# Linear attention with a mixture of experts: the opening of the first batch in another order

**Trace summary.** The page is one execution under the profiler, slowest core; times in us unless marked ns, Lnnn a source line. Parts: engine busy times, 40 slices in busy tenths (PEclk is TensorE's granted clock), DMA queues, the critical chain, the costliest instruction groups (busy, mean ns, idle before and its releaser), DMA issues.

```text
span 464.5 us, 8129 instructions
## 1 busy us (share of the span) xinstructions
PE 434.1 (93%) x2608; PEld 343.4 (74%) x2608; DVE 302.6 (65%) x899; ACT 272.0 (59%) x530; POOL 162.1 (35%) x164
## 2 busy tenths in 40 slices
PE   2999999999999999999999998999999999999940
PEld 2776776776676676676676675599999999999930
DVE  3574865975975975976976999565642222246784
ACT  2664655665665665675566563477555555555672
POOL 2101101121421431431331333177776555555550
PEclk9899999999999999999999999999999999999985
DMA  8920000000000000000000000878897977799433
GB/s 225 335 80 0 3 0 1 0 13 12 25 17 7 25 18 7 23 20 7 23 20 7 23 23 27 264 249 246 257 275 222 318 232 226 242 345 297 149 118 114
DMA packets 34442, 52.19 MB, mean 112 GB/s; under 512 B 4943, under 2 KB 24788, under 8 KB 34272
## 3 DMA queue, kind: packets, MB, share of 16 engines
q1 hardware_dynamic: 25136, 40.72, 29.2%
q0 software_dynamic: 4544, 8.54, 5.2%
q10 hardware_dynamic: 4720, 2.42, 1.8%
HBM read 39.82 MB, written 12.75 MB: 113 GB/s over the span
## 4 chain that ended last, share of the span: by engine, by line
PE 89%; DVE 4%; DMA 3%; ACT 1%; issue 1%; ACTq 1%; POOL 0%; POOLq 0%; SPq 0%; DVEq 0%
PE psA L640 15%; PE psO L532 12%; PE psG L649 9%; PE psA L434 6%; PE psA L436 6%; PE psA L435 6%; PE psS L649 6%; PE psA L511 6%; PE psG L554 3%; PE psG L523 3%; PE psG L434 3%; PE psG L435 3%; PE psA L579 3%; PE psG L436 3%; DMA bf_col<-bf 2%; PE psS L470 1%
## 5 line engine op out<-in xcount | busy, mean ns | idle before, releaser
L390 POOL DMA_INDIRECT expert_rows<-rows,pos x64 | 62.4, 975 | 114.3 <-DVE pos L1023 92.5
L415 POOL DMA_INDIRECT expert_results<-q_act,kT x56 | 55.2, 986 | 37.2 <-DVE q_act L1140 25.2
L668 ACT ACTIVATE kT<-psA,bf_col 128x512 f32<-128x512 f32 x64 | 43.9, 686 | 37.3 <-PE psA L436 36.9
L532 PE MATMUL psO<-qn,mixed 128*128 128x512 f32 x128 | 65.5, 598 | 0.0
L668 ACT ACTIVATE q_act<-psA,bf_col 128x512 f32<-128x512 f32 x64 | 43.9, 689 | 26.3 <-PE psA L436 26.2
L1054 DVE TENSOR_TENSOR qn<-q_act,psG 128x512 f32<-128x512 f32 x64 | 42.8, 681 | 5.3 <-PE psG L523 5.3
L819 DVE TENSOR_TENSOR k_lo<-psA,k_hi 128x512 fp32r<-128x512 f32 x64 | 43.6, 684 | 2.6 <-ACT k_hi L668 2.0
L511 PEld LDWEIGHTS psA<-cst,kT 128*128 128x128 f32 x256 | 30.9, 140 | 15.0 <-ACT kT L668 7.1
L434 PE MATMUL psA<-xT_hi,wk_hi 128*128 128x512 f32 x64 | 41.4, 647 | 0.0
L793 ACT ACTIVATE q_act<-psA,xT_raw 128x256 f32<-128x256 f32 x84 | 34.5, 471 | 10.7 <-PE psA L640 10.1
L511 PE MATMUL psA<-cst,kT 128*128 128x128 f32 x256 | 38.7, 274 | 1.7 <-DVE k_lo L819 1.4
(11 more groups left out here) (180 smaller groups left out, 900.5 us busy)
## 6 DMA issues: line engine op xcount, KB each, us to landing
xT_raw<-w SPq DMA_DIRECT2D x21, 578.0 KB
x_raw<-w SPq DMA_DIRECT2D x18, 578.0 KB, 5.0
kT<-expert_rows SPq DMA_DIRECT2D x28, 132.0 KB, 4.3
x<-expert_results SPq DMA_DIRECT2D x4, 512.0 KB, 6.0
xT_raw<-xT SPq DMA_DIRECT2D x1, 1792.0 KB, 10.7
q_act<-wqkvT SPq DMA_DIRECT2D x3, 512.0 KB, 8.0
rn<-expert_rows SPq DMA_DIRECT2D x11, 132.0 KB, 3.7
expert_rows<-zeros SPq DMA_DIRECT2D x9, 132.0 KB, 15.7
```

Of the source, the lines that this page charges most:

```text
L390: pool.indirect_dma_start(xs, bass.IndirectOffsetOnAxis(ap=pos_2[o % 2][:, j, k:k + 1], axis=0), rows_2[o % 2][:, j, k, :], None).then_inc ...
L415: pool.indirect_dma_start(ys, bass.IndirectOffsetOnAxis(ap=xrow[r][:, c, D:D + 1].bitcast(I32), axis=0), yrow[u][:, c, :], None, bounds_ch ...
L532: mm(psO[:, :], mixed[:, c, :], qn[:, c % 4, :], start=c == 0, stop=c == CH - 1).then_inc(o_pe, 1)
L668: return act.activation(out_, in_, func, **kw)
```

**Starting point.**

| what | value |
|---|---|
| time, median of 3 runs | 467.92 us (465.9 to 468.39) |
| the profiled execution: time, span | 466.31 us, 464.5 us |
| TensorE busy | 434.1 us (93% of the span) |
| VectorE busy, ScalarE busy | 302.6 us (65%), 272.0 us (59%) |
| fold of the key weights, TensorE | begins at 5.90 us, takes 3.39 us |
| the constants `in_small` (last `bf_col`), landed | about 11.6 us |
| first matmul of keys | 15.10 us |
| cast to `x_hi`, ScalarE | begins at 16.97 us, takes 0.63 us |
| TensorE busy from 17.20 to 25.40 us | 7.74 of 8.20 us |
| VectorE busy from 17.20 to 25.40 us | 6.95 of 8.20 us |

**Task.**

```python
def fmap(t): return relu(t @ W_f + b_f)          # per head of 64
q, k, v = split(x @ W_qkv)                       # x: 8 x 512 x 128, 16 heads
q, k = fmap(q), fmap(k)
out = (q @ (k.T @ v)) / (q @ k.sum(tokens) + 1e-6)
x = layernorm(x + out @ W_out + b_out)
p = top2(softmax(x @ gate_w.T))                  # 8 experts, 2 per token
x = layernorm(x + sum(p * expert_mlp(x)))        # 128 -> 512 -> 128, gelu
```

**Modification.** Ten f32 products of zeros (128x128) stand on TensorE ahead of the fold of the keys. The fold of the queries goes from there to behind `turn_keys(2)` of batch 0; its high part is taken on ScalarE after `key_hi(4)` and its rest on VectorE after `key_lo(5)`. VectorE takes the low parts of the key weights ahead of its casts of the constants, so that they no longer stand behind `in_c`. The gate's mean (one product into `psS`) goes to the start of `fold_values`; `gwc`, which reads it, goes behind `key_lo(7)` on VectorE, and `fold_values` waits for `gwc_ready` ahead of its third product, which writes `psS` again.

```diff
--- before.py
+++ after.py
@@ -436,25 +436,31 @@
                 return mm(outp, a_lo, b_hi, start=False, stop=stop)
 
 
+            pe.wait_ge(zero_ready, 1)
+            for _ in range(10):
+                mm(psS[:, 0:P], zeros[:, 0, 0:P], zeros[:, 0, 0:P], start=True, stop=True)
             pe.wait_ge(in_fold, 48)
             for c in range(CH):
                 last = mm(psA[:, 1, c * P:(c + 1) * P], wqkvT_sb[:, CH + c, :], wfd[:, :], start=True, stop=True)
                 if c % 4 == 3:
                     last.then_inc(fold_pe, 1)
-            pe.wait_ge(in_c, 16)
-            pe.wait_ge(in_small, 64)
-            mm(psS[:, 0:E], con("ones"), gw[:, :], start=True, stop=True).then_inc(mean_pe, 1)
-            pe.wait_ge(in_fold_q, 16)
-            for c in range(CH):
-                last = mm(psG[:, c // 4, c % 4 * P:(c % 4 + 1) * P], wqkvT_sb[:, c, :], wfd[:, :], start=True, stop=True)
-            last.then_inc(fold_pe, 1)
+
+            def fold_queries():
+
+                pe.wait_ge(in_fold_q, 16)
+                for c in range(CH):
+                    last = mm(psG[:, c // 4, c % 4 * P:(c % 4 + 1) * P], wqkvT_sb[:, c, :], wfd[:, :], start=True, stop=True)
+                last.then_inc(fold_pe, 1)
 
             def fold_values():
 
+                pe.wait_ge(in_small, 64)
+                mm(psS[:, 0:E], con("ones"), gw[:, :], start=True, stop=True).then_inc(mean_pe, 1)
                 pe.wait_ge(in_fold_v, 48)
                 pe.wait_ge(cast, 6)
-                pe.wait_ge(gwc_ready, 1)
                 for cc in range(CH):
+                    if cc == 2:
+                        pe.wait_ge(gwc_ready, 1)
                     if cc == 4:
                         pe.wait_ge(fold_lo, 3)
                     last = mm((psO, psS, psG[:, 0, :], psG[:, 1, :])[cc // 2][:, cc % 2 * 256:(cc % 2 + 1) * 256],
@@ -500,6 +506,8 @@
                     pe.wait_ge(kT_done, CH * b + c + 1)
                     if c == 0 and prev:
                         pe.wait_ge(m_first, b)
+                    if c == 0 and b == 0:
+                        pe.wait_ge(in_c, 16)
                     if c == 1 and prev:
                         pe.wait_ge(m_second, b)
                     if c == 1 and b == 0:
@@ -592,6 +600,8 @@
                         spread_norm(c + 1)
                     if cur:
                         turn_keys(c)
+                    if b == 0 and c == 2:
+                        fold_queries()
                     if prev and c:
                         output(c - 1)
                 if old:
@@ -680,10 +690,10 @@
             act.activation(warm[:, 0:1], zeros[:, 0, 0:1], ACT.Copy).then_inc(warmed, 1)
             act.wait_ge(in_x0, 16)
             hi(xT_hi[:, :], xT_raw[:, 0:S]).then_inc(xT_h, 1)
-            for i, (to, src) in enumerate(((wk_hi[:, 0:512], psA[:, 1, 0:512]), (wk_hi[:, 512:], psA[:, 1, 512:]),
-                                           (wq_hi[:, :], psG[:, :, :].rearrange("p a s -> p (a s)")))):
+            for i in range(2):
                 act.wait_ge(fold_pe, i + 1)
-                hi(to, src).then_inc(fold_hi, 1)
+                hi(wk_hi[:, i * 512:(i + 1) * 512], psA[:, 1, i * 512:(i + 1) * 512]).then_inc(fold_hi, 1)
+            act.wait_ge(in_small, 64)
 
             def exponents(o):
                 act.wait_ge(route, ROUTE_STEPS * o + TOP_AT)
@@ -739,6 +749,9 @@
                         key(c + 1)
                     if cur:
                         key_hi(c)
+                    if b == 0 and c == 4:
+                        act.wait_ge(fold_pe, 3)
+                        hi(wq_hi[:, :], psG[:, :, :].rearrange("p a s -> p (a s)")).then_inc(fold_hi, 1)
                     if old and c == 3:
                         exponents(o)
                     if old and c == 6:
@@ -843,19 +856,14 @@
             for t_ in (*run, *run_e, taken, jump):
                 dve.memset(t_[:, :], 0.0).then_inc(cleared_row, 1)
             dve.wait_ge(cleared_row, 6)
+            for i in range(2):
+                dve.wait_ge(fold_hi, i + 1)
+                at_ = slice(i * 512, (i + 1) * 512)
+                lo(wk_lo[:, at_], psA[:, 1, at_], wk_hi[:, at_]).then_inc(fold_lo, 1)
             dve.wait_ge(in_c, 16)
             dve.tensor_copy(ones_b[:, :], con("ones")).then_inc(cast, 1)
             dve.tensor_copy(tri_b[:, :], con("tri")).then_inc(cast, 1)
             dve.tensor_copy(base[:, :], con("first")).then_inc(cast, 1)
-
-            folded = [(wk_hi[:, 0:512], wk_lo[:, 0:512], psA[:, 1, 0:512]), (wk_hi[:, 512:], wk_lo[:, 512:], psA[:, 1, 512:]),
-                      (wq_hi[:, :], wq_lo[:, :], psG[:, :, :].rearrange("p a s -> p (a s)"))]
-            for i, (h_, l_, src) in enumerate(folded):
-                dve.wait_ge(fold_hi, i + 1)
-                lo(l_, src, h_).then_inc(fold_lo, 1)
-            dve.wait_ge(mean_pe, 1)
-            dve.wait_ge(in_small, 64)
-            dve.scalar_tensor_tensor(gwc[:, :], psS[:, 0:E], -1.0 / D, gw[:, :], ALU.mult, ALU.add).then_inc(gwc_ready, 1)
 
             first_ = con("first", 1)
             tb = Steps(dve, tab_step, 0)
@@ -1083,9 +1091,15 @@
                         router.mark()
                     if old and c == 5:
                         router.weigh()
+                    if b == 0 and c == 6:
+                        dve.wait_ge(fold_hi, 3)
+                        lo(wq_lo[:, :], psG[:, :, :].rearrange("p a s -> p (a s)"), wq_hi[:, :]).then_inc(fold_lo, 1)
                 if cur:
                     key_lo(CH - 1)
                 if b == 0:
+                    dve.wait_ge(mean_pe, 1)
+                    dve.wait_ge(in_small, 64)
+                    dve.scalar_tensor_tensor(gwc[:, :], psS[:, 0:E], -1.0 / D, gw[:, :], ALU.mult, ALU.add).then_inc(gwc_ready, 1)
                     for i, src in enumerate((psO[:, :], psS[:, :], psG[:, 0, :], psG[:, 1, :])):
                         dve.wait_ge(fold_pe, 4 + i)
                         dve.tensor_copy(vo[:, i * 512:(i + 1) * 512], src).then_inc(fold_lo, 1)
```

**Outcome.** Slower: a run takes 1.1% more time than it did.

The change makes the kernel slower: 472.45 us (median of 10, 470.23 to 473.86) against 467.1 us for the kernel before (median of 10; the 467.92 us given ahead is the median of the first three of these), a ratio of 1.0109 with a 95% interval of 1.0086 to 1.0133. The profiled execution took 473.47 us; its span is 471.7 us against 464.5 us, 7.2 us more. The medians lie 5.35 us apart: the profile after is one of the slower executions of its kernel, the profile before one of the faster.

A forecast was written before the change was run, and what follows sets the result against it. Transfers, TensorE, then VectorE bound the opening, and TensorE from the queries on. 1.3 us gained at `key(1)`, less 1.4 and 1.2 among the keys and the `gwc` wait, put queries 2.5 us later: 470.6 us, range 467.8 to 473.0.

The forecast's parts named there:

- The gain at the front stops at `x_raw`: Opening: ScalarE waits to cast `x_raw`, landing at 15.56 us; `key(1)` starts near 16.2 instead of 17.49, leaving 1.3 us.
- The work put among the keys costs about 2.6 us, and `gwc` comes behind it: Batch 0 keys: query fold adds 1.4 us net, its rest 1.2 on VectorE; keys end at 29.9, `gwc` at 30.15 us.
- From the third value product, into `psS`, to the first query 2.40 us: End of the value fold: 2.40 us to the first query as before, so queries start near 32.6 us.
- TensorE's clock: up to 1.5 us more, if it falls ahead of `key(1)`: Idle time before `key(1)`: if TensorE's clock falls there, up to 1.5 us more are lost.
- Nothing behind gives it back: From the first query on: TensorE sets the pace, so the queries' 2.5 us later start is not recovered.
- The way to the other side: `x_raw` earlier, 467.0 us: Opening: `x_raw` lands nearly with the constants, keys move up 3.3 us more, time 467.0 us; no separate chance given.

**Why the prediction was right, and where it was wrong.**

The direction and the range were right: forecast 470.6 us within 467.8 to 473.0, measured 472.45 us. The size was not: a loss of 2.7 us was forecast and 5.35 us were measured. That 472.45 us still lies inside the range is partly luck, since the forecast was added to a time before of 467.92 us, 0.8 us above the median of ten. The main cause of the loss is that the change took the fold of the queries (and the gate's mean) out of time in which the keys wait for transfers in any case and put it into the chain of the first keys, which could hardly start sooner because `key(1)` (the second chunk's step on ScalarE) stands behind the cast that needs the transfer of `x_raw`. Two numbers show it. With the fold of the queries and its two parts alone put back ahead of the keys, the kernel took 467.74 us, 0.3% over before instead of 1.1%. With the fold left where the change put it and only the cast of `x_raw` moved behind the keys, it took 465.66 us, 0.2% under before.

Point by point:

- *The gain at the front stops at `x_raw`.* Right, and even less was left than forecast. `key(1)` was forecast for 16.2 us; it started at 16.90 and 17.44 us in two profiles, 17.49 before. The transfer took 7.4 and 8.1 us (7.3 forecast), but it was issued at 8.97 and 8.79 us instead of 8.26: the issue of the two transfers of `x<-wout` ahead of it on the same queue took 5.67 and 5.55 us instead of 4.94. Why that took longer was not tested; over all eight profiles the transfer was issued between 8.18 and 9.95 us.
- *The work put among the keys costs about 2.6 us, and `gwc` comes behind it.* Right where the clock is full. With products of zeros put into TensorE's idle stretches, 13.7 us passed from the start of `key(1)` (17.40) to the end of `gwc` (31.12); before, 11.07 us passed from `key(1)` to the last key part. That is 2.65 us more, with 0.16 us of `gwc` in it.
- *From the third value product, into `psS`, to the first query 2.40 us.* Right at the full clock (2.51 us in the kernel with the products of zeros), wrong in the first profile after (4.19 us).
- *TensorE's clock: up to 1.5 us more, if it falls ahead of `key(1)`.* This is the step that failed, by its size: the 1.5 us were worked out from no row and stood outside the sum. The clock fell there in both profiles (0.53 and 0.56 of full speed in the 6 us behind), and in one of them a second time among the value products (0.59), which was not foreseen. From the start of `key(1)` to the first query it took 20.51 and 18.45 us. With the idle stretches filled by products of zeros, no wait shortened and the clock full, it took 16.28 us, against 16.4 us in the forecast (from 16.2 to 32.6 us). So the clock took about 4.2 and 2.2 us in those two executions, both slower than the median of their group of runs. In the times it is 0.2 to 0.4% of the kernel (ratios of 1.0109 and 1.0091 against 1.0070), with intervals that overlap.
- *Nothing behind gives it back.* Right: first query 7.30 us later, span 7.2 us longer. In all eight profiles, those of the experiments included, 434.1 to 434.6 us passed from the start of the first query to the end of the span.
- *The way to the other side: `x_raw` earlier, 467.0 us* (470.6 less 3.3 us is 467.3). The condition did not occur. With the cast of `x_raw` moved behind the keys, which takes the same wait away by another road, the time was 465.66 us.

The ten products of zeros ahead of the first fold are neither gain nor loss that could be measured: without them the time was 473.17 us (ratio 1.0133 against 1.0109, intervals overlapping), and `key(1)` waited for the same transfer.

What is not settled: the parts do not add. Putting back the gate's mean and `gwc` alone gave 469.32 us, the fold of the queries alone 467.74 us, moving the cast alone 465.66 us, and each of these also changes when the clock falls.

On the clock, the Trainium skill ("TensorE: Matmul & The Clock Gate", What's actually happening) says that the low level is the default and that "activity releases the throttle". The traces here agree: 0.53 behind an idle stretch of 3.38 us, 1.00 with the same stretch filled.

**What to carry to other kernels.**

Before work is moved off the front of a pipeline, look for the wait that ends last there in program order on each engine, here a cast between the first key and the second; if it stays, the work that is moved away was free and the place it goes to may not be. An early start that ends in a wait can cost twice, since here TensorE then ran what came next at half the clock (0.53); count that in the sum when a forecast leaves TensorE idle for some microseconds. Putting this cast, whose result nothing among the keys reads, behind the keys turned a loss of 1.1% into a gain of 0.2%; what it brings to the kernel before by itself was not tested.

**What the runs showed of the hardware.**

- Products of zeros on TensorE kept the granted clock at 1.00: over the 4.0 us ahead of the turn of the second chunk of keys and the 3.5 us behind it in the kernel with the idle stretches filled, where it was 0.84 and then 0.53 without them.
- An idle time of 1.72 us ahead of the value products was followed by half the clock in one execution (0.59) and by the full clock in another of the same kernel (1.00), and also in the kernel with the cast moved. An idle time of that length does not decide it by itself. The Trainium skill ("TensorE: Matmul & The Clock Gate", A second HAM failure mode: psum-queue depth-cycling) tells of frequent short idle times between groups of matmuls that make the clock swing between its levels; in the first of these profiles it swung so (0.53, 1.00, 0.59), in the second it stayed at 1.00 behind this idle time.
- The ten products of zeros ahead of the fold of the key weights did not shorten it every time: with them the fold took 2.05 us in five profiles and 3.78 us in one (the one with the gate's mean put back); without them it took 3.39 and 3.75 us. The profile gives a granted clock of 1.00 over all of these folds, so there it does not tell them apart.
- Executions of the kernel after spread over 470.23 to 473.86 us, and their spans go with their mean granted clock: 468.4 us at 0.981 and 472.1 us at 0.973.
